# Cross-attention and expert layer on eight cores: mask products over 128 rows, 34 opening idle products for 28, joint outputs in two stages of banks, and pair 1's last value product ahead of pair 0's turn

**Profiler page.** How to read it: one execution, slowest core, us unless ns; L and a number is a source line. 1 busy time by engine, 2 the same in 40 slices (tenths; PEclk the granted TensorE clock), 3 DMA queues, 4 the chain that set the end, 5 groups by cost and what they waited for, 6 DMA issues and landing times.

```text
span 71.3 us, 1333 instructions; the slowest of 8 cores (64.4 to 71.3 us)
## 1 busy us (share of the span) xinstructions
PE 64.8 (91%) x486; PEld 52.4 (74%) x486; DVE 26.9 (38%) x93; ACT 31.1 (44%) x82; POOL 7.7 (11%) x23
## 2 busy tenths in 40 slices
PE   4979999999996999995899999999999999999920
PEld 4959531446532688794799989999999999899910
DVE  1048400303359583566106523940097000001980
ACT  0703210000307707480158886888755555525500
POOL 5707000000022000035002230000000000000000
PEclk9999999999999999999999999999999999999999
DMA  0798989999999999999972000000000000000002
GB/s 0 186 303 281 274 269 271 317 320 306 285 349 356 347 361 336 322 308 313 343 274 117 0 5 0 0 9 0 0 0 0 0 0 0 0 9 0 0 0 64
DMA packets 3710, 11.27 MB, mean 158 GB/s; under 512 B 428, under 2 KB 1028, under 8 KB 3704
## 3 DMA queue, kind: packets, MB, share of 16 engines
q1 hardware_dynamic: 3408, 10.97, 48.1%
q10 hardware_dynamic: 296, 0.22, 1.4%
HBM read 11.07 MB, written 0.11 MB: 157 GB/s over the span
## 4 chain that ended last, share of the span: by engine, by line
PE 70%; DVE 12%; DMA 5%; issue 5%; POOL 2%; ACT 1%; POOLq 1%; DVEq 0%
PE S_ps L405 16%; PE S_ps L421 10%; PE S_ps L281 9%; PE O_ps L421 7%; DMA mats_sb<-in_mats_dram 5%; PE O_ps L308 5%; DVE acc_sb L629 4%; PE S_ps L256 4%; PE S_ps L296 3%; PE O_ps L289 3%; PE S_ps L252 2%; PE O_ps L264 2%; DVE xn_sb L623 1%; PE O_ps L275 1%; PE O_ps L339 1%
## 5 line engine op out<-in xcount | busy, mean ns | idle before, releaser
L522 ACT ACTIVATE H_sb<-S_ps,mats_sb 128x112 f32<-128x112 f32 (+1 forms) x52 | 20.2, 390 | 11.8 <-PE S_ps L405 9.8
L405 PE MATMUL S_ps<-xT_sb,w_sb 128*128 128x112 f32 (+1 forms) x104 | 22.8, 302 | 0.0
L405 PEld LDWEIGHTS S_ps<-xT_sb,w_sb 128*128 128x128 f32 x104 | 15.7, 191 | 0.2 <-issue 0.2
L421 PE MATMUL O_ps<-w_sb,H_sb 128*112 128x128 f32 x64 | 12.5, 276 | 0.0
L421 PE MATMUL S_ps<-w_sb,H_sb 128*112 128x128 f32 x64 | 9.7, 274 | 0.0
L421 PEld LDWEIGHTS S_ps<-w_sb,H_sb 128*112 128x112 f32 x64 | 9.1, 177 | 0.3
L421 PEld LDWEIGHTS O_ps<-w_sb,H_sb 128*112 128x112 f32 x64 | 9.0, 179 | 0.1
L281 PE MATMUL S_ps<-ctxT_sb,qT_sb 128*56 128x500 f32 x24 | 8.2, 797 | 0.0
L575 DVE TENSOR_REDUCE pmax_sb<-S_ps 128x1 f32<-128x500 f32 x6 | 4.1, 676 | 9.3 <-PE S_ps L281 9.2
L629 DVE SCALAR_TENSOR_TENSOR acc_sb<-S_ps,comb_sb,acc_sb 112x128 f32<-112x128 f32 x8 | 2.8, 351 | 10.9 <-PE S_ps L421 10.6
L490 ACT ACTIVATE probs_sb<-S_ps,nbias_sb 128x500 f32<-128x500 f32 x6 | 4.0, 674 | 5.7 <-DVE nbias_sb L584 5.7
(11 more groups left out here) (108 smaller groups left out, 59.0 us busy)
## 6 DMA issues: line engine op xcount, KB each, us to landing
w_sb<-in_w_dram SPq DMA_DIRECT2D x9, 512.0 KB, 19.3
ctxT_sb<-in_ctxT_dram SPq DMA_DIRECT2D x6, 500.0 KB, 8.5
ctxN_sb<-in_ctx_dram SPq DMA_DIRECT2D x5, 512.0 KB, 15.2
rows_sb<-in_rows_dram SPq DMA_DIRECT2D x1, 224.0 KB, 14.3
mats_sb<-in_mats_dram SPq DMA_DIRECT2D x1, 151.0 KB, 9.1
mats_sb<-in_mats_dram ACTq DMA_DIRECT2D x1, 129.0 KB, 3.9
X_sb<-in_x_dram SPq DMA_DIRECT2D x1, 112.0 KB, 3.6
out_dram<-fin_sb SPq DMA_DIRECT2D x1, 56.0 KB, 1.6
```

What stands on the lines that cost most here:

```text
L405: mm(UB[n % UR][:, 0:(p1 - p0) * T2], w[:, e, m * P:(m + 1) * P], xT[:, p0 * T2:p1 * T2], start=True, stop=True)\
L421: last = mm(bank[0:T2, i * D:(i + 1) * D], h, w2, start=(m == 0), stop=(m == MC - 1))
L522: A(H[:, n % HR, 0:(p1 - p0) * T2], UB[n % UR][:, 0:(p1 - p0) * T2], ACT.Relu, bias=b1[:, b:b + 1]).then_inc(relued, 1)
```

**Old kernel.**

| | us |
|---|---|
| time, median of 3 runs | 72.94 (72.80 to 72.99) |
| profiled execution: its time / span of the slowest core (0) | 73.02 / 71.3 |
| spans of cores 0 to 3 | 71.3, 64.7, 65.0, 66.6 |
| spans of cores 4 to 7 | 64.4, 66.7, 68.1, 65.1 |
| mean granted TensorE clock, cores 0 to 3 | 0.998, 0.995, 1.000, 0.966 |
| the same, cores 4 to 7 | 1.000, 0.974, 0.950, 1.000 |
| core 0: TensorE busy / VectorE / ScalarE / GpSimd | 64.8 / 26.9 / 31.1 / 7.7 |

**Task.**

```python
x = x + xattn(layernorm(x), ctx, ctx, mask)     # x 32x56x128, ctx 32x1500x128
x = x + ffn(layernorm(x))
def xattn(Q, K, V, pad_mask):
    q, k, v = Q @ Wq + bq, K @ Wk + bk, V @ Wv + bv
    s = where(pad_mask == 0, -1e9, (q @ k.T) / sqrt(128))
    return layernorm(softmax(s) @ v @ Wo + bo) * g0 + beta0
def ffn(h):                                     # 8 experts, hidden 512, top 2
    n = rmsnorm(h) * norm_weight
    p = sigmoid(n @ router_w.T)                 # top-2 of 8, weights divided by their sum
    routed = sum_e comb[:, e] * (relu(n @ ew1[e] + eb1[e]) @ ew2[e] + eb2[e])
    return relu(n @ sw1 + sb1) @ sw2 + sb2 + routed
```

**Change tried.** The selecting tile and the mask row become 128 rows high (4 used, the rest zero, set by VectorE at the start). `WARM` goes from (28, 8, 6) to (34, 4, 6). The outputs of experts 6 and 7 go to the banks of the single experts once those are taken, experts 4 and 5 are taken while 6 and 7 are computed, and pair 1's final bank is another. `pv(1, 2)` stands ahead of `turn_x(0)`.

```diff
@@ -29,6 +29,7 @@
 T2 = 2 * SQ
 T = NP * T2
 SPLIT = 4
+EARLY = 2
 
 
 JOBS = [(e, p, p + 1) for p in range(NP) for e in range(SPLIT)] + [(e, 0, NP) for e in range(SPLIT, NX)]
@@ -45,7 +46,7 @@
 MATS1 = 2 * P + 2
 COLS = 2 + NE + NX * MC
 PV_ORDER = ((1, 0, 2), (0, 1, 2))
-WARM = (28, 8, 6)
+WARM = (34, 4, 6)
 SCALE = 1.0 / float(D) ** 0.5
 MASKED = -1.0e30
 LN_EPS = 1e-5
@@ -77,11 +78,11 @@
         ident = sb("ident_sb", [P, P])
         zeros = sb("zeros_sb", [P, P])
         idle = sb("idle_sb", [P, P], BF16)
-        sel = sb("sel_sb", [NB, NP * P], BF16)
+        sel = sb("sel_sb", [P, NP * P], BF16)
         low = sb("low_sb", [T2, NE, NE])
         mneg = sb("mneg_sb", [P, NP])
         mi = sb("mi_sb", [NB, SK], I32)
-        mrow = sb("mrow_sb", [NB, SK], BF16)
+        mrow = sb("mrow_sb", [P, SK], BF16)
 
         X = sb("X_sb", [T2, NP, D])
         XB = sb("XB_sb", [T2, NP, D])
@@ -142,11 +143,13 @@
         Wqk_bank, xq_bank, cq_bank = OM[0], [OM[1], OM[0]], OM[0]
         early_warm_bank, Wvo_bank, nat_bank = S[1][2], OM[1], OM
         UB = S[0]
-        route_bank, out_bank = S[1][0], [S[1][0], OM[0]]
+        route_bank, out_bank = S[1][0], [S[1][0], S[1][1]]
 
         def y_slot(e, p):
 
-            return (OM[p], e) if e < SPLIT else (S[1][1 + p], e - SPLIT)
+            if e < SPLIT:
+                return OM[p], e
+            return (S[1][1 + p], e - SPLIT) if e < SPLIT + EARLY else (OM[p], e - SPLIT - EARLY)
 
         mats1_in, mats2_in, rows_in, b2_in = sem("mats1_in"), sem("mats2_in"), sem("rows_in"), sem("b2_in")
         x_in, mask_in = sem("x_in"), sem("mask_in")
@@ -155,7 +158,7 @@
         w_in = [sem(f"w_in{e}") for e in range(NX)]
         out_sent = sem("out_sent")
 
-        idle_set, zeros_set, gaps_set = sem("idle_set"), sem("zeros_set"), sem("gaps_set")
+        idle_set, zeros_set, gaps_set, mrow_set = sem("idle_set"), sem("zeros_set"), sem("gaps_set"), sem("mrow_set")
         ident_made, sel_made, low_made, mneg_set = sem("ident_made"), sem("sel_made"), sem("low_made"), sem("mneg_set")
         mrow_made, bq_rep_made, bv_rep_made = sem("mrow_made"), sem("bq_rep_made"), sem("bv_rep_made")
         pool_step, dve_step = sem("pool_step"), sem("dve_step")
@@ -387,9 +390,9 @@
             pv(1, 0)
             pe.wait_ge(pT_act, 3)
             pv(1, 1)
-            turn_x(0)
             pe.wait_ge(pT_act, 4)
             pv(1, 2)
+            turn_x(0)
 
             def up(n):
                 e, p0, p1 = JOBS[n // MC]
@@ -408,6 +411,8 @@
             def down(n):
                 j, m = n // MC, n % MC
                 e, p0, p1 = JOBS[j]
+                if e == SPLIT + EARLY and m == 0:
+                    pe.wait_ge(y_taken, NP * SPLIT)
                 pe.wait_ge(relued, n + 1)
                 for p in range(p0, p1):
                     h = H[:, n % HR, (p - p0) * T2:(p - p0 + 1) * T2]
@@ -436,7 +441,7 @@
             def add_biases():
                 pe.wait_ge(combT_made, 1)
                 pe.wait_ge(b2_in, 16)
-                pe.wait_ge(y_taken, 4)
+                pe.wait_ge(y_taken, NP * (SPLIT + EARLY))
                 for p in range(NP):
                     mm(out_bank[p][0:T2, 0:D], combT[:, p * T2:(p + 1) * T2], b2[:, :], start=True, stop=False)
 
@@ -544,7 +549,7 @@
 
             def mask_row(c):
                 ks = slice(c * SN, (c + 1) * SN)
-                V.tensor_scalar(mrow[:, ks], mi[:, ks], 0.0, MASKED, ALU.is_equal, ALU.mult).then_inc(mrow_made, 1)
+                V.tensor_scalar(mrow[0:NB, ks], mi[:, ks], 0.0, MASKED, ALU.is_equal, ALU.mult).then_inc(mrow_made, 1)
 
             def norm_x0(p):
                 dve.wait_ge(x0_rstd, p + 1)
@@ -554,6 +559,7 @@
             V.memset(idle[:, :], 0.0).then_inc(idle_set, 1)
             V.memset(zeros[:, :], 0.0).then_inc(zeros_set, 1)
             V.memset(xn0T[:, :, :, SQ:HALF], 0.0).then_inc(gaps_set, 1)
+            V.memset(mrow[:, :], 0.0).then_inc(mrow_set, 1)
 
             dve.wait_ge(x_in, 16)
             for p in range(NP):
@@ -561,6 +567,7 @@
                 own(V.bn_aggr(mv0[:, p, :], st0[:, p, :]))
                 V.tensor_scalar(ve0[:, p:p + 1], mv0[:, p, 1:2], LN_EPS, None, ALU.add).then_inc(x0_stat, 1)
             norm_x0(0)
+            dve.wait_ge(mrow_set, 1)
             dve.wait_ge(mask_in, 16)
             mask_row(0)
             norm_x0(1)
@@ -701,8 +708,14 @@
                 took(taken)
                 take_y(e, 1)
                 taken += 1
+            dve.wait_ge(downed, (NP * SPLIT + EARLY) * MC)
+            for e in range(SPLIT, SPLIT + EARLY):
+                for p in range(NP):
+                    took(taken)
+                    take_y(e, p)
+                    taken += 1
             dve.wait_ge(downed, SHARED * MC)
-            for e in range(SPLIT, NE):
+            for e in range(SPLIT + EARLY, NE):
                 for p in range(NP):
                     took(taken)
                     take_y(e, p)
```

**Estimate beforehand.** TensorE bounds the kernel and the last core sets the time. With core 0 recovered, 66.6 - 1.2 + 0.3 = 65.7 us of span plus 1.65 gives 67.3; all clean gives 65.8. Forecast 67.0 us, range 65.2 to 70.0.

**Outcome.** Faster: a run takes 8.3% less time than it did.

| | before | after |
|---|---|---|
| time, median (4 executions each) | 72.97 us (72.80 to 73.28) | 66.79 us (66.77 to 67.42) |
| ratio to before | | 0.9168, 95% interval 0.9091 to 0.9244 |
| profiled execution: its time / slowest span | 73.02 / 71.3 us (core 0) | 66.81 / 65.1 us (core 2) |
| fastest span | 64.4 us (core 4) | 62.9 us (core 6) |

What follows compares the result with a forecast made beforehand.

Steps and rivals of the forecast that it cites:

- Who ends last: Core 0's TensorE, at half speed after a 0.51 us gap before L339, accounts for the whole 6.9 us span difference.
- 34 end at 4.66 ... so the gap all but closes and core 0 should speed up near 5 us like the others: Opening idle products: 34 instead of 28 nearly close core 0's gap before the first matrices, removing its 6.9 us lag.
- The way to the other side: Four products fewer behind L340 make a new gap; half speed lasts 1.5 us longer, the 1.2 saved is eaten: 73.2 us.
- may keep some cores from the fall; I count on most, not all: 128-row mask products may spare most of cores 3, 5, 6 the fall to clock 0.50 near 10.7 us (spans 66.6 to 68.1).
- The wait for the normalized rows: Pair 1's last value product (1 us) fills the 0.95 us wait for pair 0's normalized rows, saving about 0.5 us.
- The end: Four additions instead of eight left at the end finish near 67.2 instead of 68.73, saving about 0.7 us.
- Cores without a gap lose up to 0.3 to the later start: On cores that wait for nothing, the longer opening of idle products costs up to 0.3 us.
- The sum: One core dipping briefly: 65.7 us span plus 1.65 gives 67.3; all clean 65.8, a fall like core 6's 68.8.

**Why the time was forecast well, and one step behind it was wrong.**

The main cause of the gain is the height of the mask products. Made 128 rows high in the kernel before, with nothing else changed, they took it from 73.16 to 68.05 us (ratio 0.9296, interval 0.9235 to 0.9358); the whole change measured 67.33 beside it (ratio 0.9076). By the ratios that is 7.0 of 9.2 per cent, three quarters of the gain. Another pair says the same: with 28 opening idle products and both late changes (the additions in two stages, and pair 1's last value product first) in both kernels, masks of 128 rows took 66.24 us and masks of 4 rows 71.54, on one chip, and no execution of the first was as slow as the quickest of the second (66.64 against 68.52).

In the traces TensorE starts at the lower of its two levels of clock, and on most cores it rose between 3.7 and 7.1 us; some cores missed that rise and were still slow at 8 us. High masks work in two ways. With them the three cores seen to miss the rise were at full speed by about 8.4, 9.9 and 12.9 us; with four rows four of five stayed slow to between 19.3 and 20.5, and the fifth, fast by 8.9, fell again behind 12.3. And the fall to a granted clock of 0.50 near 10.7 us is rare. Over all kernels with four-row masks, 25 of 184 spans of cores were at 69 us or more and 39 had a mean granted clock of 0.975 or less; with 128 rows it was none of 160 (the longest is 66.8) and 5 of 160. How much that is worth depends on how often cores are slow: on another chip the kernel before had a median of 69.82, and high masks with the 34 opening products took 67.68, 2.1 us less.

**Who ends last: right.** The prediction said that core 0 was at half speed behind a gap of 0.51 us and that this was the whole difference of 6.9 us to the fastest core. After the change its products with the values begin at 18.90 instead of 25.42, 6.5 us earlier, and its span is 64.2 instead of 71.3.

**"34 end at 4.66 ... so the gap all but closes and core 0 should speed up near 5 us like the others": wrong as the cause.** The prediction gave the slow core's 6.9 us to six more opening idle products; they are not what brought it back. This is the step that failed. With the opening put back to 28 products and the high masks kept, the kernel took 66.24 us and no core was over 64.9, although one core of the profiled execution idled 0.87 us before its matrices. With 34 products and four-row masks it took 69.61, with a core at 70.4 in one of four executions. Nor does the gap stay closed: in one execution of the kernel after, a core's matrices landed at 5.3 us and left 0.47 us idle.

What the prediction read into the gap itself does hold. In the eight profiled executions, before, after and of the experiments, 13 of 64 cores waited 0.27 us or more for the first matrices. Five of them were at full speed already (their first product with the matrices took 0.49 us instead of 0.80), and none of these missed the rise; the other eight all did, and no further core did. With 28 products 11 of 32 cores waited so, with 34 it was 2 of 32. So six more products make a missed rise rarer. Where masks are low that may be worth something: side by side, with both late changes, 34 products gave 69.61 us and one span in 32 at 69 us or more, 28 gave 71.54 and five, from four executions each. With high masks no run shows a gain from them.

The way to the other side, four products fewer behind the first matrices making a new gap, did not come about: in the profiled execution after, cores at full speed idled up to 0.89 us there, and none fell.

**"may keep some cores from the fall; I count on most, not all": right in kind, far too small in rank.** The prediction expected high masks to spare some cores the fall near 10.7 us, behind spans of 66.6 to 68.1, and nothing for the core at 71.3. It did not ask how core 0, once slow, could stay slow for 15 us (4.74 to 19.8) while TensorE was busy without a break. The low and narrow products in that stretch were in the trace: six masks of four rows, six products of two or four columns. That the height costs nothing was right: three mask products at full speed take 0.80 us with 4 rows and with 128, and setting the row to zero took VectorE 0.68 us at 1.29, ahead of its wait for the input. The load of the selecting tile into TensorE took 92 ns with 4 rows and 98 with 128 (medians, core 4 before and core 0 after). The Trainium skill, "TensorE: Matmul & The Clock Gate", section "Step-by-step: what each phase is for", says that the time of a weight load goes by columns and that rows do not matter; the 92 and 98 ns agree within 6 ns.

**The wait for the normalized rows: right.** Moving pair 1's last value product ahead was forecast to save 0.5 us. On core 4 the time from the turning of pair 1's probabilities to the first up-products fell from 5.59 us (22.85 to 28.44) to 5.09 (23.88 to 28.97). The idle 0.95 us is filled, 0.44 of a new wait for ScalarE's copy is exposed.

**The end: right.** Taking experts 4 and 5 while 6 and 7 are computed was forecast to save 0.7 us. From TensorE's last product to the end of the span there were 3.16 us before (68.14 to 71.3); after, on the slowest core, 2.4 (62.7 to 65.1). For both late changes together 1.2 was forecast. The kernel before with these two alone ran beside the kernel before: the median span of the cores at full speed (granted clock of 0.99 or more, span under 69) was 63.8 us against 64.8. With both undone and the opening and masks kept, the kernel took 67.68, 0.9 above the 66.79 of the whole change, measured apart. The high masks alone and the whole change, which differ in the opening too, are 0.7 us apart in the medians and 2.2 per cent, 1.6 us, in the ratios. So about 1 us is shown, and 1.2 is not excluded.

**"Cores without a gap lose up to 0.3 to the later start": not settled.** The first product with the matrices begins at 4.66 instead of 4.02 where nothing is awaited. With masks of four rows and both late changes, 28 and 34 products ran side by side, and the median span of the cores at full speed was 63.8 and 63.7 us: no loss shows. Pairs with high masks were measured apart and disagree: with the late changes the median span was 63.25 with 28 and 63.9 with 34, without them 65.35 with 28 and 64.4 with 34.

**The sum.** 67.0 was forecast and 66.79 measured; that they lie so near is in part luck. The forecast assumed one core still dipping at 66.6 less 1.2 plus 0.3, 65.7 us of span; in the profiled execution after, none dipped, and the longest span was 65.1. For that case the same sum gave 65.8 us of time, 1.0 under the measured. That slowest core waited for its loads: its first product with the matrices began at 4.93 us, and it idled 0.53 and 0.42 us for the context. Such waits seem to have taken the place of the dips. And the largest term, the end of the slow core, came in although its cause was named wrongly, because the high masks were in the same change.

What stays open is why the height matters to the clock. The runs show that it does: the two kinds of mask products take equally long and differ only in their rows, 4 or 128, of which 124 hold zeros. The Trainium skill, "TensorE: Matmul & The Clock Gate", section "What's actually happening", describes a gate that opens with the engine's recent activity at a moment that differs from start to start; the traces agree in that, in one execution of the kernel after, core 1 was fast at its first product with the matrices (0.49 us at 4.82), while core 0 was slow there (0.75 us at 4.66) and fast only at its masks (0.80 us at 7.17). A gate that went by busy time alone, though, would not have left core 0 before at the lower level, busy without a pause from 4.74 to 19.8 us; here the measurement decides. No run tried a height between 4 and 128, or high rows in one operand only.

**What to carry to other kernels.**

On eight cores compare the slowest core with the fastest, line by line: here nearly a factor of two in like matmuls (1.92 against 1.05 us) was the clock, even where the recorded clock read 1.00. Where an early stretch of TensorE consists of products over few rows, try them at full height with zeros if that costs no columns, ahead of adding idle products; this kernel is one case. And when two changes act on the same stretch, price each by a run of its own; a story that fits the core that ended last need not name the part that moved it.

**What the runs showed of the hardware that was not expected.**

- TensorE stayed at its lower level for 15 us while busy without a break: on the slowest core before, three mask products took 1.43 us instead of 0.80 and four score products 1.92 instead of 1.05, until about 19.8 us; the granted clock read 1.00 all the while. Falls from the upper level do show in it (0.50).
- With 128-row masks, 124 of the rows zeros and of equal duration at full speed, a core with the same slow start (1.46 us for three masks at 7.74) was fast 2 us later, another (1.46 at 8.61) 4 us later.
- The length of a wait ahead of the first matrices does not decide whether a core misses the rise: 0.77 and 0.85 us did no harm on cores that were already fast (first product 0.49 us), while 0.27 us on a core that was not yet fast was followed by a missed rise.
- A fast core can fall without idling: with four-row masks one was busy without a break from 1.1 us on and had a granted clock of 0.50 from 10.6 to 17.2 us. With 128-row masks a core fell after 0.58 us without work between small products, while one before idled as long in the same place (0.58 us) and kept its clock to 10.8.
- The kernel before differed between chips in how often a core missed the rise: 3 of 56 spans at 69 us or more on one, 15 of 56 on another, with medians of 69.82 and 73.16 us for the same program.
